# A TensorE loop that was written out, rolled into a hardware loop, with the value products moved behind the second half

## The chip, the cores and the metric

The kernel runs on one core of one Trainium2 chip. The metric is the device time of one execution in microseconds, the median of several runs.

## What is computed

A decoder of two layers on one sequence of 2048 tokens with 256 channels. The change touches the first block only: self-attention with 16 heads of 16 channels, whose softmax works on scores rounded to bfloat16.

```
qkv = (xs @ qkv_w.T)                       # xs: convolved input, 2048 x 256
q, k, v = heads of 16 channels, bfloat16   # 16 heads, 2048 x 16 each
scores = einsum('bhqd,bhkd->bhqk', q, k) / 4
attn = softmax(scores, axis=-1)
o = einsum('bhqk,bhkd->bhqd', attn, v)
x = layernorm(x + o @ out_w.T)
...                                        # cross-attention, a mixture of 16 experts,
...                                        # causal attention, cross-attention, routed FFN
```

## The kernel before

The program is written engine by engine. Each engine has one stream of instructions and the engines order their work by semaphores; `wait_ge(s, v)` holds an engine's stream until semaphore `s` has reached `v`. The stages stand one after another with a barrier between them. The change is in the second part of `l0_attention_heads`, which computes the 16 heads.

A step is 128 queries of one head against all 2048 keys, so there are NS = 256 steps, 16 per head. The keys are taken in two halves of 1024. Step n does this:

- TensorE, `scores` (line 250): for each half two products of 512 columns into the PSUM tile `pS[half]`. There is one such tile per half, so the scores of a half wait until VectorE has read those of the step before (`s_rd`).
- VectorE, `rounded` (line 300): one instruction of 128x1024 per half rounds the scores to bfloat16 into `rows` and takes the row maximum. Between these come small operations: `maximum` (306), `negated` (310), and at every second step `sums` (315), `recip` (319) and `quotients` (323), which divide the finished outputs of the steps n-7 and n-6.
- GpSimd (line 361): subtracts the maximum from `rows`, in halves.
- TensorE, `transposes` (line 261): eight 128x128 transposes per half into `pP[half]`. They wait for GpSimd (`s_df`) and for ScalarE having emptied the tile (`s_ex`).
- ScalarE (line 372): exponential of 128x1024 from `pP[half]` into `prT`.
- TensorE, `values` (line 271): 16 products of 17 columns (16 channels and a column of ones, for the sums), accumulated in `pO`. They wait for ScalarE (`s_ex`) and, for every second step, for VectorE having read `pO` (`s_oc`).

TensorE works ahead: in step n it issues the scores of n+3, the transposes of n and the values of n-2. Its order before the change is, for each half: scores, transposes, eight of the 16 value products. VectorE, GpSimd and ScalarE already run 244 of the 256 steps in a hardware loop (`run`, the loop at line 235: eight steps written out, 61 iterations of four steps, four steps written out). TensorE has all 256 steps written out in its stream.

Where a stream is in a hardware loop, a wait's value and an operand's address depend on the loop variable and stand in registers. The profile shows the instructions that compute them as ALU_OP (one operation) and FUSED_REGOPS (several at once), and the jump back as COMPARE_BRANCH. TensorE has such loops in later stages: the mixture of experts (line 2094, eight iterations, two experts each, one operand at a register address at line 2120, wait values by the helper at line 46), and the routing of the last block (line 2255, 50 iterations of one product).

Of the kernel before, what the change touches and what calls it, by code (L numbers as in the profile page):

```python
# [13 lines left out]
P = 128  # L14
T = 2048
# [59 lines left out]
def l0_attention_heads(nc, A, G, sems):  # L75
# [5 lines left out]
    H, HD = 16, 16  # L81
    with ExitStack() as ctx:
# [3 lines left out]
        v1 = m.sb("v1", [P, NT, 16, HD + 1], BF16)  # L86
# [85 lines left out]
        qT = m.sb("qT", [P, H * T], BF16)  # L172
        kT = m.sb("kT", [P, H * T], BF16)
# [39 lines left out]
        with ExitStack() as c2:  # L213
            m2 = Mem(nc, c2, sems)
            NS = H * 16
            NU = 4
            rows = [m2.sb(f"rows{i}", [P, T], BF16) for i in range(NU)]
            prT = [m2.sb(f"prT{i}", [P, 16, P], BF16) for i in range(NU)]
# [5 lines left out]
            pS = [m2.ps(f"pS{i}", [P, 1024]) for i in range(2)]  # L224
# [6 lines left out]
            def run(eng, step):  # L231

                for n in range(2 * NU):
                    step(n, n % NU)
                with eng.Fori(2, NS // NU - 1) as b:
                    for u in range(NU):
                        step(b * NU + u, u)
                for n in range(NS - NU, NS):
                    step(n, n % NU)

            with nc.Block() as block:
                @block.tensor
                def _(pe_):
                    def scores(n, half):

                        if n >= 1:
                            pe_.wait_ge(s_rd, 2 * (n - 1) + half + 1)
                        for a in range(2):
                            k0 = n // 16 * T + half * 1024 + a * 512
                            mm = nc.tensor.matmul(pS[half][:, a * 512:(a + 1) * 512], qT[:, n * P:(n + 1) * P],  # L250
                                                  kT[:, k0:k0 + 512], start=True, stop=True)
                        mm.then_inc(s_sc, 1)

                    def transposes(n, u, half):
                        pe_.wait_ge(s_df, 2 * n + half + 1)

                        if n >= 1:
                            pe_.wait_ge(s_ex, 2 * (n - 1) + half + 1)
                        for k in range(8):
                            kt = half * 8 + k  # L260
                            mm = nc.tensor.transpose(pP[half][:, k, :], rows[u][:, kt * P:(kt + 1) * P],  # L261
                                                     G.ident_b[:, :])
                        mm.then_inc(s_tp, 1)

                    def values(n, u, part):
                        if part == 0:
                            pe_.wait_ge(s_ex, 2 * n + 2)
                            if u % 2 == 0 and n >= 4:
                                pe_.wait_ge(s_oc, n - 2)
                        for kt in range(8 * part, 8 * part + 8):  # L270
                            mm = nc.tensor.matmul(pO[u // 2][:, u % 2, :], prT[u][:, kt, :], v1[:, n // 16, kt, :],
                                                  start=(kt == 0), stop=(kt == 15))
                        if part == 1:
                            mm.then_inc(s_o, 1)

                    def step(n, u):
                        for half in range(2):
                            if n + 3 < NS:
                                scores(n + 3, half)
                            transposes(n, u, half)  # L280
                            if n >= 2:
                                values(n - 2, (u - 2) % NU, half)

                    pe_.wait_ge(s_one, 1)
                    for n in range(3):
                        scores(n, 0)
                        scores(n, 1)
                    for n in range(NS):
                        step(n, n % NU)
                    for n in (NS - 2, NS - 1):  # L290
                        for part in range(2):
                            values(n, n % NU, part)

                @block.vector
                def _(dve):
                    def rounded(n, u, half):

                        wait(dve, s_tp, 2 * (n - NU) + 2, n - NU)
                        dve.wait_ge(s_sc, 2 * n + half + 1)
                        nc.vector.tensor_scalar(rows[u][:, half * 1024:(half + 1) * 1024], pS[half][:, :],  # L300
                                                1.0, None, ALU.mult, ALU.max,
                                                accum_out=mx[u][:, half:half + 1]).then_inc(s_rd, 1)

                    def maximum(n, u):
                        dve.wait_ge(s_rd, 2 * n + 2)
                        nc.vector.tensor_tensor(mb[u][:, :], mx[u][:, 0:1], mx[u][:, 1:2], ALU.max).then_inc(s_mx, 1)

                    def negated(n, u):
                        dve.wait_ge(s_mx, n + 1)
                        nc.vector.tensor_scalar(mn[u][:, :], mb[u][:, :], -1.0, None, ALU.mult).then_inc(s_mc, 1)  # L310

                    def sums(n, b):

                        dve.wait_ge(s_o, n + 2)
                        nc.vector.tensor_copy(sb_[b][:, :], pO[b][:, :, HD]).then_inc(s_sum, 2)

                    def recip(n, b):
                        dve.wait_ge(s_sum, n + 2)
                        nc.vector.reciprocal(rs[b][:, :], sb_[b][:, :]).then_inc(s_rc, 2)

                    def quotients(n, b):
                        dve.wait_ge(s_rc, n + 2)
                        nc.vector.tensor_tensor(o_nat[:, bass.ds(n % 16, 2), bass.ds((n // 16) * HD, HD)],
                                                pO[b][:, :, 0:HD],
                                                rs[b][:, :].unsqueeze(2).to_broadcast([P, 2, HD]), ALU.mult)\
                            .then_inc(s_oc, 2)

                    def step(n, u):

                        first = isinstance(n, int) and n == 0  # L330
                        outputs = u % 2 == 1 and (not isinstance(n, int) or n >= 7)
                        b = (u - 7) % NU // 2
                        if not first:
                            maximum(n - 1, (u - 1) % NU)
                        if outputs:
                            sums(n - 7, b)
                        rounded(n, u, 0)
                        if not first:
                            negated(n - 1, (u - 1) % NU)
                        if outputs:  # L340
                            recip(n - 7, b)
                        rounded(n, u, 1)
                        if outputs:
                            quotients(n - 7, b)

                    run(dve, step)
                    maximum(NS - 1, NU - 1)
                    negated(NS - 1, NU - 1)
                    for n in (NS - 6, NS - 4, NS - 2):
                        for part in (sums, recip, quotients):  # L350
                            part(n, n % NU // 2)

                @block.gpsimd
                def _(pool):
                    def step(n, u):
                        pool.wait_ge(s_mc, n + 1)

                        pool.sem_inc(s_go, 1)
                        for half in range(2):
                            r = rows[u][:, half * 1024:(half + 1) * 1024]  # L360
                            nc.gpsimd.tensor_scalar(r, r, mn[u][:, 0:1], 1.0, ALU.add, ALU.mult).then_inc(s_df, 1)  # L361

                    run(pool, step)

                @block.scalar
                def _(act):
                    def step(n, u):

                        wait(act, s_o, n - NU + 1, n - NU)
                        for half in range(2):  # L370
                            act.wait_ge(s_tp, 2 * n + half + 1)
                            nc.scalar.activation(prT[u][:, half * 8:(half + 1) * 8, :], pP[half][:, :, :], ACT.Exp,  # L372
                                                 scale=1.0 / HD ** 0.5).then_inc(s_ex, 1)

                    run(act, step)


def wait(eng, sem, value, step):

    if not isinstance(step, int) or step >= 0:  # L380
        eng.wait_ge(sem, value)
# [2158 lines left out]
```

## Time and profile before

| | us |
|---|---|
| median of 3 runs | 4276.42 (4263.0 to 4279.28) |
| the profiled execution | 4276.42 |
| its span, first to last instruction | 4274.4 |
| TensorE / VectorE / ScalarE / GpSimd busy | 3500.5 / 2457.6 / 1754.6 / 1590.0 |

The busy time of an engine is that of its data path. Instructions that its queue handles alone (registers, branches, semaphores) are not in it. PE is TensorE, PEld its weight loads, DVE is VectorE, ACT ScalarE, POOL GpSimd; a q behind a name (PEldq) marks a record of the engine's queue.

### The profile page before, as it was taken

To read this page: it belongs to the slowest core of one execution; us is meant where nothing else is said; L and a number is where in the kernel's file an instruction comes from. 1 tells how busy PE (TensorE), PEld (TensorE's weight loads), DVE (VectorE), ACT (ScalarE), POOL (GpSimd) and SP (SyncE) were. 2 spreads that over 40 slices of the span, in tenths; PEclk is the share of its full clock that TensorE was granted. 3 is DMA by queue.
4 is the path that set the end of the run, shared out by engine and by line. 5 is a ranking of instruction groups with operands and counts; after the bars stand their busy time and mean duration, and the time that the engine had idled before them with its cause. 6 is when DMAs were issued, how large, how long until landed. Compare 5 with 4: busy or idle time off the path is not lost. (4 is left out here: it accounts for less than half of the span.)

```text
span 4274.4 us, 63286 instructions
## 1 busy us (share of the span) xinstructions
PE 3500.5 (82%) x23430; PEld 1992.9 (47%) x23609; DVE 2457.6 (57%) x5577; ACT 1754.6 (41%) x2220; POOL 1590.0 (37%) x1049
## 2 busy tenths in 40 slices
PE   7888888889999999999771374788888888898268
PEld 4666666635455455555350263344543333334235
DVE  2999999826566666666327402223277577762352
ACT  2777777723444444444301121111235455553230
POOL 1787887606787778778700021000100000000000
PEclk9999999989999999999985686898879799986579
DMA  0000000000000000000021453000121112100010
GB/s 30 2 2 2 2 2 2 24 24 3 11 11 8 11 11 11 8 11 8 20 80 42 113 173 90 32 1 1 25 23 14 14 14 25 17 1 3 1 33 20
DMA packets 80335, 98.35 MB, mean 23 GB/s; under 512 B 24341, under 2 KB 64024, under 8 KB 78681
## 3 DMA queue, kind: packets, MB, share of 16 engines
q1 hardware_dynamic: 77018, 90.51, 8.3%
q0 software_dynamic: 3072, 4.34, 0.5%
q8 instruction: 183, 3.00, 0.3%
q14 instruction: 62, 0.51, 0.0%
HBM read 66.29 MB, written 16.93 MB: 19 GB/s over the span
## 5 line engine op out<-in xcount | busy, mean ns | idle before, releaser
L1273 DVE TENSOR_REDUCE x0hm<-x0pM 128x1 f32<-128x400 f32 (+1 forms) x1024 | 524.0, 564 | 239.7 <-PE x0pM L1189 239.6
L300 DVE TENSOR_SCALAR_CACHE_REDUCE rows<-pS 128x1024 bf16<-128x1024 f32 x512 | 621.8, 1217 | 18.1 <-PE pS L250 1.7
L361 POOL TENSOR_SCALAR rows<-rows,mn 128x1024 bf16<-128x1024 bf16 x512 | 567.8, 1122 | 145.2 <-DVE mn L310 145.2
L1650 DVE TENSOR_REDUCE x1hm<-x1pM 128x1 f32<-128x400 f32 (+1 forms) x1024 | 513.5, 567 | 162.7 <-PE x1pM L1564 162.5
L372 ACT ACTIVATE prT<-pP 128x1024 bf16<-128x1024 bf16 x512 | 524.0, 1025 | 189.6 <-PE pP L261 189.2
L1729 ACT ACTIVATE x1pr<-x1pST 128x1024 f32<-128x1024 f32 (+1 forms) x416 | 405.1, 1021 | 347.7 <-PE x1pST L1595 347.5
L1158 POOL TENSOR_TENSOR x0acc<-x0acc,x0pr 128x1024 f32<-128x1024 f32 (+1 forms) x176 | 419.6, 2384 | 110.5 <-ACT x0pr L1360 92.7
L1158 POOL TENSOR_TENSOR x0acc<-x0acc,o_nat 128x1024 f32<-128x1024 f32 (+1 forms) x176 | 419.7, 2385 | 62.5 <-ACT o_nat L1360 42.1
L1564 PE MATMUL x1pM<-x1sk,x1sq 64*128 64x400 f32 (+1 forms) x1024 | 344.0, 426 | 66.9 <-DVE x1hm L1650 43.6
L250 PE MATMUL pS<-kT,qT 128*128 128x512 bf16 x855 | 273.3, 386 | 117.5 <-DVE rows L300 104.7
L1360 ACT ACTIVATE o_nat<-x0pST 128x1024 f32<-128x1024 f32 (+1 forms) x208 | 213.2, 1025 | 299.2 <-PE x0pST L1223 297.3
L1360 ACT ACTIVATE x0pr<-x0pST 128x1024 f32<-128x1024 f32 (+1 forms) x208 | 213.1, 1025 | 284.5 <-PE x0pST L1223 284.4
L261 PEld LDWEIGHTS pP<-ident_b,rows 128*128 128x128 bf16 x4096 | 271.6, 98 | 121.6 <-issue 1.6
L2246 POOL MEMSET f_tri<- 128x128 f32 x1 | 0.2, 210 | 870.1 <-POOLq L586 870.1
L261 PE MATMUL pP<-ident_b,rows 128*128 128x128 bf16 x4096 | 312.7, 219 | 1.0 <-POOL rows L361 0.5
L1189 PE MATMUL x0pM<-x0kh,x0qh 64*128 64x400 f32 (+1 forms) x1024 | 275.8, 393 | 7.1 <-DVE x0ql L1267 1.1
L1564 PEld LDWEIGHTS x1pM<-x1sk,x1sq 64*128 64x128 f32 x1024 | 167.7, 200 | 219.0 <-DVE x1hm L1650 181.9
L1609 PE MATMUL x1pO<-x1pr,x1v 128*32 128x512 f32 (+1 forms) x1664 | 238.7, 647 | 14.1 <-ACT x1oc L1736 13.5
L1223 PE MATMUL x0pST<-x0qh,x0kh 64*128 64x512 f32 (+1 forms) x832 | 223.8, 450 | 0.0
L1189 PEld LDWEIGHTS x0pM<-x0kh,x0qh 64*128 64x128 f32 x1024 | 148.5, 188 | 139.9 <-issue 63.8
L1235 PE MATMUL x0pO<-x0pr,x0v 128*64 128x512 f32 (+1 forms) x832 | 211.6, 606 | 0.1
L1235 PE MATMUL x0pO<-o_nat,x0v 128*64 128x512 f32 (+1 forms) x832 | 211.4, 606 | 0.0
(349 smaller groups left out, 5432.7 us busy)
## 6 DMA issues: line engine op xcount, KB each, us to landing
m_w<-in_moe_w1T SPq DMA_DIRECT2D x16, 1024.0 KB, 4.9
m_w<-in_moe_w2T SPq DMA_DIRECT2D x16, 1024.0 KB, 5.4
heads_d<-x0on SPq DMA_DIRECT2D x32, 256.0 KB, 2.4
x0ooT<-heads_d SPq DMA_DIRECT2D x4, 2048.0 KB, 17.7
x1sq<-x1qh SPq DMA_DIRECT2D x32, 128.0 KB, 4.8
x1sk<-x1kh SPq DMA_DIRECT2D x32, 100.1 KB, 3.6
rows_d<-m_xr SPq DMA_DIRECT2D x1, 2176.0 KB, 7.8
acc_d<-m_zero SPq DMA_DIRECT2D x1, 2056.0 KB, 9.1
```

The lines of the kernel that those rows point to most:

```text
L261: mm = nc.tensor.transpose(pP[half][:, k, :], rows[u][:, kt * P:(kt + 1) * P], G.ident_b[:, :])
L300: nc.vector.tensor_scalar(rows[u][:, half * 1024:(half + 1) * 1024], pS[half][:, :], 1.0, None, ALU.mult, ALU.max, accum_out=mx[u][:, half ...
L361: nc.gpsimd.tensor_scalar(r, r, mn[u][:, 0:1], 1.0, ALU.add, ALU.mult).then_inc(s_df, 1)
L372: nc.scalar.activation(prT[u][:, half * 8:(half + 1) * 8, :], pP[half][:, :, :], ACT.Exp, scale=1.0 / HD ** 0.5).then_inc(s_ex, 1)
L1158: nc.gpsimd.tensor_tensor(total[0:r, :, :], total[0:r, :, :], pr[n % NP][0:r, :, :], ALU.add)\
L1189: filled(nc.tensor.matmul(bank(name)[:, 0:w], qh[g % 3][half, t * P:(t + 1) * P], kh[g // 4 % 2][half, c0:c0 + w], start=True, stop=True), ...
L1235: mm = nc.tensor.matmul(pO[64 * a:64 * a + 64, :], v_all[0:r, kt, c:c + HD], pr[n % NP][0:r, a, :], start=(kt == 0), stop=(kt == NK - 1))
L1273: emptied(nc.vector.tensor_reduce(hm[g % 2][:, a, t, i % 8 // 2:i % 8 // 2 + 1], bank(name)[:, 0:w], AX.X, ALU.max, negate=True), name)
L1360: nc.scalar.activation(pr[n % NP][0:r, :, :], pST[n % 2][0:r, :, :], ACT.Exp, scale=HD ** -0.5)\
L1564: filled(nc.tensor.matmul(bank(name)[:, 0:w], q[part, c:c + P], k[part, c0:c0 + w], start=True, stop=True), name)
L1650: emptied(nc.vector.tensor_reduce(hm[u % 2][:, a, t, i % 8 // 2:i % 8 // 2 + 1], bank(name)[:, 0:w], AX.X, ALU.max, negate=True), name)
L1729: nc.scalar.activation(pr[step % 3][0:r, g::2, :], pST[n % 2][0:r, :, :], ACT.Exp, scale=HD ** -0.5).then_inc(s_ex, 1)
```

## The change

TensorE's stream in this stage goes through the same `run` as the others': eight steps written out, a loop of 61 iterations of four steps, four steps written out. Inside the loop the step number n is an expression of the loop variable, so that addresses (`bass.ds(...)`) and wait values are computed in registers. The helper `wait` (line 378) waits where its last argument is not a negative number. The 16 value products of step n-2 now stand together, after the transposes of the second half; before, eight stood after each half. `vv` is `v1` seen as one row of columns, so that one register holds the offset.

```diff
                     def scores(n, half):
-                        if n >= 1:
-                            pe_.wait_ge(s_rd, 2 * (n - 1) + half + 1)
+                        wait(pe_, s_rd, 2 * (n - 1) + half + 1, n - 1)
                         for a in range(2):
-                            k0 = n // 16 * T + half * 1024 + a * 512
-                            mm = nc.tensor.matmul(pS[half][:, a * 512:(a + 1) * 512], qT[:, n * P:(n + 1) * P],
-                                                  kT[:, k0:k0 + 512], start=True, stop=True)
+                            mm = nc.tensor.matmul(
+                                pS[half][:, a * 512:(a + 1) * 512], qT[:, bass.ds(n * P, P)],
+                                kT[:, bass.ds((n // 16) * T + half * 1024 + a * 512, 512)],
+                                start=True, stop=True)
                         mm.then_inc(s_sc, 1)
 
                     def transposes(n, u, half):
                         pe_.wait_ge(s_df, 2 * n + half + 1)
-                        if n >= 1:
-                            pe_.wait_ge(s_ex, 2 * (n - 1) + half + 1)
+                        wait(pe_, s_ex, 2 * (n - 1) + half + 1, n - 1)
...
-                    def values(n, u, part):
-                        if part == 0:
-                            pe_.wait_ge(s_ex, 2 * n + 2)
-                            if u % 2 == 0 and n >= 4:
-                                pe_.wait_ge(s_oc, n - 2)
-                        for kt in range(8 * part, 8 * part + 8):
-                            mm = nc.tensor.matmul(pO[u // 2][:, u % 2, :], prT[u][:, kt, :], v1[:, n // 16, kt, :],
+                    def values(n, u):
+                        pe_.wait_ge(s_ex, 2 * n + 2)
+                        if u % 2 == 0:
+                            wait(pe_, s_oc, n - 2, n - 4)
+                        for kt in range(16):
+                            mm = nc.tensor.matmul(pO[u // 2][:, u % 2, :], prT[u][:, kt, :],
+                                                  vv[:, bass.ds((n // 16) * 16 * (HD + 1) + kt * (HD + 1), HD + 1)],
                                                   start=(kt == 0), stop=(kt == 15))
-                        if part == 1:
-                            mm.then_inc(s_o, 1)
+                        mm.then_inc(s_o, 1)
 
                     def step(n, u):
+                        ahead = not isinstance(n, int) or n + 3 < NS
                         for half in range(2):
-                            if n + 3 < NS:
+                            if ahead:
                                 scores(n + 3, half)
                             transposes(n, u, half)
-                            if n >= 2:
-                                values(n - 2, (u - 2) % NU, half)
+                        if not isinstance(n, int) or n >= 2:
+                            values(n - 2, (u - 2) % NU)
...
-                    for n in range(NS):
-                        step(n, n % NU)
-                    for n in (NS - 2, NS - 1):
-                        for part in range(2):
-                            values(n, n % NU, part)
+                    run(pe_, step)
+                    values(NS - 2, (NS - 2) % NU)
+                    values(NS - 1, (NS - 1) % NU)
```

## Rows read from the trace of the kernel before

**Rows 1.** The page, part 2: busy tenths in 40 slices of the span.
```profile
PE   7888888889999999999771374788888888898268
...
DVE  2999999826566666666327402223277577762352
```

**Rows 2.** Head stage: us; PE, PEld, DVE, ACT, POOL busy (records), clock, DMA share, GB/s.
```profile
130.00:830.00 700.00, 586.21 (x8946) 459.50 (x9112) 678.79 (x1897) 519.91 (x509) 561.45 (x508) 1.00 0.01 2
```

**Rows 3.** Waits, 130 to 830 us: total us, times, longest us.
```profile
PE pS L250 <- DVE rows L300: 102.3, 288, 0.6
```

**Rows 4.** Line 235, the loops: durations min/median/max ns, first and last start us.
```profile
L235 DVEq FUSED_REGOPS  x61: 84/85/92, 141.1 to 806.8; - x61
...
L235 ACTq ALU_OP  x61: 35/35/35, 159.9 to 824.6; - x61
L235 ACTq COMPARE_BRANCH  x61: 40/45/45, 160.0 to 824.7; - x61
```

**Rows 5.** Timeline of one half step, TensorE and VectorE: start us, us.
```profile
501.11 0.60 PE L250 MATMUL pS<-kT,qT 128*128 128x512 bf16 x2 [0.36 <-DVE rows L300]
...
501.56 0.61 PE L261 MATMUL pP<-ident_b,rows 128*128 128x128 bf16 x8
501.95 0.31 PEld L271 LDWEIGHTS pO<-v,prT 128*128 128x128 bf16 x8
502.00 0.35 PE L271 MATMUL pO<-v,prT 128*128 128x17 bf16 x8
...
502.38 0.11 PEld L250 LDWEIGHTS pS<-kT,qT 128*128 128x128 bf16 x2
502.61 1.23 DVE L300 TENSOR_SCALAR_CACHE_REDUCE rows<-pS 128x1024 bf16<-128x1024 f32 x1
```

**Rows 6.** TensorE's queue at lines 2120, 46 (2415 to 2421 us) and 2094.
```profile
L2120 PEld LDWEIGHTS m_pE<-m_b,ones x32: 181/182/184, 2422.0 to 2621.4; 1*128 1x128 f32 x32
...
L2120 PEldq FUSED_REGOPS  x16: 55/55/66, 2419.9 to 2619.2; - x16
...
L46 PEldq ALU_OP  x8: 32/32/39, 2416.3 to 2419.6; - x8
...
L2094 PEldq COMPARE_BRANCH  x8: 76/208/241, 2429.2 to 2619.4; - x8
```

**Rows 7.** Single iterations: lines 2120 and 2094 (2428 to 2430 us), 2255 (4000 to 4002 us).
```profile
L2120 PEldq FUSED_REGOPS  x1: 55/55/55, 2428.9 to 2428.9; - x1
...
L2094 PEldq ALU_OP  x1: 32/32/32, 2429.1 to 2429.1; - x1
L2094 PEldq COMPARE_BRANCH  x1: 241/241/241, 2429.2 to 2429.2; - x1
L2094 PEldq FUSED_REGOPS  x1: 56/56/56, 2429.5 to 2429.5; - x1
...
L2255 PEldq ALU_OP  x1: 36/36/36, 4000.7 to 4000.7; - x1
L2255 PEldq COMPARE_BRANCH  x1: 207/207/207, 4000.8 to 4000.8; - x1
```

**Rows 8.** Line 323, VectorE's queue: the address with modulo and division.
```profile
L323 DVEq FUSED_REGOPS  x183: 53/267/269, 146.6 to 817.1; - x183
```

**Rows 9.** DMA: instruction packets of 130 to 830 and 2409 to 2620 us; a landing.
```profile
q8 instruction: 74, 1.21, 0.7%
...
q8 instruction: 1, 0.02, 0.0%
...
heads_d<-x0on SPq DMA_DIRECT2D x32, 256.0 KB, 2.4
```

**Rows 10.** Windows of later stretches, columns as in rows 2.
```profile
2409.00:2620.00 211.00, 151.73 (x825) 130.59 (x826) 17.16 (x78) 46.84 (x136) 41.03 (x43) 0.81 0.58 178
...
2570.00:2580.00 10.00, 5.55 (x25) 5.15 (x26) 0.49 (x2) 1.05 (x4) 2.38 (x4) 0.52 0.42 125
...
3970.00:4060.00 90.00, 25.79 (x88) 22.02 (x88) 30.15 (x176) 25.15 (x132) 0.00 (x0) 0.50 0.00 0
```

More of the change, by code:

```diff
@@ L263, in transposes @@
                         mm.then_inc(s_tp, 1)
-                    def values(n, u, part):
-                        if part == 0:
-                            pe_.wait_ge(s_ex, 2 * n + 2)
-                            if u % 2 == 0 and n >= 4:
-                                pe_.wait_ge(s_oc, n - 2)
-                        for kt in range(8 * part, 8 * part + 8):
-                            mm = nc.tensor.matmul(pO[u // 2][:, u % 2, :], prT[u][:, kt, :], v1[:, n // 16, kt, :],
+                    def values(n, u):
[5 more added lines that the diff above has]
+                                                  vv[:, bass.ds((n // 16) * 16 * (HD + 1) + kt * (HD + 1), HD + 1)],
                                                   start=(kt == 0), stop=(kt == 15))
-                        if part == 1:
-                            mm.then_inc(s_o, 1)
+                        mm.then_inc(s_o, 1)
                     def step(n, u):
+                        ahead = not isinstance(n, int) or n + 3 < NS
                         for half in range(2):
-                            if n + 3 < NS:
+                            if ahead:
                                 scores(n + 3, half)
                             transposes(n, u, half)
-                            if n >= 2:
-                                values(n - 2, (u - 2) % NU, half)
+                        if not isinstance(n, int) or n >= 2:
+                            values(n - 2, (u - 2) % NU)
+                    vv = v1[:, :, :, :].rearrange("p t c n -> p (t c n)")
                     pe_.wait_ge(s_one, 1)
```

## The prediction

> **What bounds the kernel now.** The page comes first: TensorE is the busiest engine over the whole span (table above), but slices 2 to 7, where the change lies, show VectorE at 9 and TensorE at 8 [rows 1]. The window of the head stage [rows 2] settles it: in 700 us VectorE is busy 678.8 us (97%), TensorE 586.2 (84%), at granted clock 1.00. The longest wait of TensorE in the stage is for VectorE's `rows` (line 300), 102.3 us in 288 pieces [rows 3], and VectorE's own idle time, 21 us in all, leaves no room for a wait on TensorE: VectorE sets the pace, TensorE has air. The pace is in the register rows of line 235 [rows 4]: VectorE's loop opens 61 times, first at 141.1 and last at 806.8 us, so 665.7 / 60 = 11.095 us per iteration of four steps, **2.774 us per step**.
>
> The timeline of a step [rows 5] shows how much air. In one half TensorE loads for the scores at 501.11, begins the transposes at 501.56 and the values at 502.00, and is through at 502.35: 1.24 us, tail included. The next half starts at 502.38. So it is 2.48 of 2.77 us by records.
>
> That counts the array. What the change puts on TensorE is work for its *queue*, which those rows do not count as busy. I therefore read the queue's own records of lines where the kernel has such work today [rows 6 to 8].
>
> **The change, part by part.**
>
> *The order.* Today 8 value products follow each half's transposes; then all 16 follow the second half. This alone I price at nothing. The scores of a half are done about 0.9 us before VectorE starts on them (501.71 against 502.61, [rows 5]); the first half of the next step can come later by one run of 8 values, 0.35 us, which leaves over 0.5. The cover would have to shrink by that 0.5 before anything showed. The results of the values come half a step later; VectorE reads them at step n-7 and ScalarE waits for n-4, while they are issued at n-2, so there is a step to spare.
>
> *The loop.* 244 of 256 steps (61 iterations of four) become a loop with addresses and wait values in registers. Matmuls stay the same in number and shape. What is added is the register instructions, counted from the source with today's loops as the pattern. Line 2120, the only TensorE matmul with a register address inside a repeated loop, has one FUSED_REGOPS for each of its 16 executions [rows 6]; the eight waits of line 46 with a loop value have one ALU_OP each [rows 6]. So per step: 16 for the values (each `kt` has its own offset), 5 for the scores (four matmuls; the first has two addresses and a division, too much for one), and 7.5 for the wait values (two scores, four for the transposes, one and a half for the values). That is **28.5 per step**, and three per iteration for the loop itself.
>
> *The price of one.* By its record it is 32 to 56 ns (FUSED_REGOPS 55 and 56, ALU_OP 32 and 36) [rows 6, 7]. But record is not occupancy. In [rows 7] the ALU_OP at 2429.1 lasts 32 ns and the branch behind it starts at 2429.2; the same 0.1 us stands between them in the iteration at 4000.7, though nothing lies between the two. The branch at 2429.2 lasts 241 ns and the next register instruction starts at 2429.5; FUSED_REGOPS of line 2120 starts at 2428.9 and the ALU_OP behind it, after one matmul, at 2429.1. So one register instruction takes some 0.10 us from start to start, 0.06 over its record. ScalarE's loop prints 0.1 between the same two at both ends (159.9 and 160.0, 824.6 and 824.7, [rows 4]). The print is to 0.1, so each distance alone is uncertain by as much. The bounds are 0.05 (the record alone) and 0.13 (2428.9 to 2429.1, with rounding); I take 0.115 where a matmul hangs on it and 0.10 for a wait value, nearer the upper end, since each pair read shows the gap.
> The Trainium skill (Perfetto Trace Analysis, section "Sequencer-only Instruction (DRAIN, etc)") says that the profiler reports only the execution of such an instruction, and neither fetch and decode before it nor the update behind it; by the record alone the sum below would be under 2.77 us and the change free, by the start-to-start distances it is not. The trace's distances agree with the page.
>
> *Divisions.* `n // 16` stands once for the scores and once for the values. VectorE's FUSED_REGOPS of line 323, with a modulo and a division, takes 267 ns [rows 8], that of line 235, without, 85 [rows 4]: (267 - 85) / 2 = 0.09 us each. Bounds are 0 and 0.18.
>
> *The loop's end.* ALU_OP 0.10, COMPARE_BRANCH 0.208 to 0.241 plus 0.06, first FUSED_REGOPS 0.11: 0.48 us per iteration [rows 6, 7], 0.12 per step.
>
> *The matmuls' own passage through the queue.* 8 weight loads of values pass in 0.31 us [rows 5], so a pair takes 0.04 at most. For values and scores it is inside the 0.115; for the 16 transposes it is 0 to 0.6, and I take 0.2, because the 0.13 above holds a whole matmul and hardly exceeds the pair without one.
>
> *The sum per step, in the queue:* 16 x 0.115 + 5 x 0.115 + 7.5 x 0.10 + 2 x 0.09 + 0.12 + 0.2 = 1.84 + 0.575 + 0.75 + 0.18 + 0.12 + 0.2 = **3.67 us**. An engine's queue is one stream, and I take it that nothing in it passes a wait, so this work cannot be saved up while TensorE waits. It exceeds VectorE's 2.774 and TensorE's array time; the queue becomes the bound and everything else waits for it. All 36 products' array time fits beneath it, in bursts. The loss is (3.67 - 2.774) x 244 = 0.896 x 244 = 218.6 us. The profiled execution took 4276.42 us (span 4274.4), which is also the median of the runs shown: 4276.4 + 218.6 = **4495 us**. Other stages are untouched.
>
> *Instruction transport* falls: 74 packets, 1.21 MB, in the stage [rows 9]. At a DMA share of 0.01 it delays nothing today, so its removal gains nothing.
>
> **The rivals.**
>
> *A. The register work is hidden: no change.* If an instruction costs its record alone, the sum is 28.5 x 0.05 + 0.18 + 0.08 + 0.2 = 1.9 us, below 2.774, and the time stays at 4276. For it: GpSimd, VectorE and ScalarE already run such loops in this stage at no visible cost, and FUSED_REGOPS of line 2120 runs at 2419.9, 2.1 us ahead of its matmul at 2422.0 [rows 6], so the queue does run ahead. Against it: running ahead helps only as long as the throughput suffices, and those engines have one to four register instructions per microsecond-long operation. The point from which it decides: (2.774 - 0.18 - 0.12 - 0.2) / 28.5 = 0.080 us each. Under that it is true, over it every 10 ns costs 0.285 us a step, 70 us in all.
>
> *B. TensorE's clock falls too.* The stage runs at clock 1.00 with the array busy 84% [rows 2]. In two later stretches, one with 25.8 us of TensorE work in 90 and one with 5.6 in 10, the granted clock is 0.50 and 0.52, the level of 1.2 GHz [rows 10]. After the change it would be busy some 2.2 to 2.5 of 3.67 us, and hardly in the long run of values. At half speed the scores and transposes of a step take 2 x 2 x (0.45 + 0.44) = 3.56 us (start to start, [rows 5]) and 16 values, as an estimate from their 0.31 us for eight, 0.8: 4.36 us, the array sets the pace, (4.36 - 2.774) x 244 = 387, 4663 us. Against it: no idle stretch inside the new step would be much longer than 0.1 us, and at 84% busy the clock never fell in 700 us.
>
> *C. The jump back has to fetch its instructions.* The stage's 18,058 matrix records and their waits are 1.21 MB [rows 2, 9], some 65 bytes each; the loop's body, about 405 instructions, is 26 KB, more than one instruction packet (1.21 MB / 74 = 16.4 KB). The nearest transfer lands in 2.4 us [rows 9]. Unhidden once in each of 61 iterations it adds 146 us: 4641 us. Against it: the loop at line 2094, some 223 instructions (1651 records over eight iterations, [rows 10], and 17 in the queue) or 14.5 KB, ran in 211 us with one packet on the queue that carries most instructions [rows 9] and a branch of 0.24 us. That body is smaller than a packet, so the row does not decide.
> The Trainium skill (Runtime: NRT & Kernel Launch, section "Instruction fetch mechanics") says that a taken branch whose target is outside the two pages at hand has to wait for a fetch; it also gives TensorE 128 KiB of instruction memory, into which this body fits. That no fetch stall shows at line 2094 agrees with both; no row has a body this size.
>
> *D. Faster.* Only the order could do it: the second half's scores come 0.35 us sooner. VectorE is 97% busy, so at most 3% of 677 us, 20 us: 4256.
>
> **How the numbers follow.** My case 0.63, A 0.15, B 0.11, C 0.08, D 0.03. The main case's own range, from steps of 3.25 to 4.1 us, is 4393 to 4600. With B and C inside, and below it the stretch down to where the queue only just outweighs VectorE, the range is **4300 to 4670**; it leaves out A, D and sums at the upper bounds (28.5 x 0.13 + 0.36 + 0.12 + 0.6 = 4.8 us per step, 4770), about 2 in 10. About 0.5%, 21 us, is what a measurement of this kernel can tell from no change: A and most of D are within it, B, C and my case slower: faster 0.02, same 0.16, slower 0.82.
>
> **What the profile after would show.** VectorE's loop opens about every 14.7 us, not 11.1. VectorE's busy share in the stage falls to about 73%, and a wait of some 200 us for `pS` (line of the scores) appears that is absent today; TensorE's wait for `rows` all but goes. TensorE's queue has about 7,100 register records in this stage, and value matmuls stand 0.11 to 0.13 us apart instead of packed. The clock stays at 1.00. I am wrong if these records number well below 20 per step (offsets folded into the instructions), or if they stand closer than 0.08 us: then A. A stall of microseconds at each branch means C; matmul records that double in length mean B.

## The result, and the profile after

| | before | after |
|---|---|---|
| median, us (4 runs each, side by side) | 4274.3 (4263.0 to 4279.28) | 4459.43 (4454.3 to 4464.01) |
| the profiled execution, us | 4276.42 | 4444.53 |

The ratio is 1.0436, 95% interval 1.0412 to 1.0461: 185 us slower, where the prediction said 218.6 (4495 us, range 4300 to 4670).

The page of the kernel after, part 2, busy tenths in 40 slices (now of 4442.5 us, so 111 us each), answers to [rows 1]:

```profile
PE   7888888888999999999967157478889888888368
...
DVE  2877777772566665666632820232257667772352
```

VectorE's 9s in the head stage are now 7s and the stage is a slice longer. TensorE stays at 8 and 9: its tenths alone would not tell that its queue has become the bound. The window of the head stage, with the columns of [rows 2], in which 180 us more are needed for the same work:

```profile
130.00:1010.00 880.00, 770.29 (x8938) 608.57 (x9060) 683.16 (x1890) 489.86 (x506) 558.95 (x506) 1.00 0.00 0
```

VectorE is busy for 683 us as before (679), now 78% of the window instead of 97%. TensorE's busy time rises from 586 to 770 us although its products are the same: products that stand apart fill more time with their records (the timeline below shows 16 of them in 1.47 us, where [rows 5] has eight in 0.35). The share of busy time is therefore no sign here that the array became the bound. The waits of the same window (columns of [rows 3]):

```profile
ACT prT L371 <- PE pP L260: 398.6, 260, 8.7
POOL rows L360 <- DVE mn L309: 321.1, 253, 1.6
DVE rows L299 <- PE pS L248: 188.6, 244, 1.1
PEld pS L248 <- issue: 100.5, 245, 0.7
PE pS L248 <- DVE rows L299: 70.2, 135, 0.9
PE pS L248 <- issue: 39.3, 122, 0.9
```

The third line is the new one that matters: once per step of the loop (244 times) VectorE waits for scores, 188.6 us together, which is the size of the loss. The fourth and the last hint at its cause: "issue" means that TensorE was idle with nothing in the profile to wait for. I read it as the array waiting for its own queue; the experiments test that.

The loop rows of line 235, which answer to [rows 4]:

```profile
L235 DVEq FUSED_REGOPS  x61: 84/85/92, 141.4 to 983.0; - x61
...
L235 PEldq FUSED_REGOPS  x61: 68/68/79, 148.9 to 993.8; - x61
...
L235 PEldq COMPARE_BRANCH  x61: 83/215/252, 164.0 to 1007.6; - x61
```

TensorE's loop opens 61 times in 844.9 us: 14.08 us per iteration, **3.520 us per step** against 2.774 before, and (3.520 - 2.774) x 244 = 182 us. The loss lies here. (The two profiled executions differ by only 168 us, since the stages behind the loop took some 14 us less in the second; executions of the kernel before differ among themselves by 16 us.)

What fills that step is in the records of TensorE's queue in the loop, line by line (last of the three durations is the longest, in ns); line 270 is the values, 248 the scores, 255, 265 and 380 the wait values:

```profile
L248 PEldq FUSED_REGOPS  x1220: 42/46/138, 149.5 to 1005.1; - x175
L255 PEldq FUSED_REGOPS  x122: 42/46/51, 149.9 to 998.0; - x122
L255 PEldq ALU_OP  x122: 32/32/32, 150.9 to 998.6; - x122
L265 PEldq FUSED_REGOPS  x61: 46/46/46, 151.1 to 995.2; - x61
L270 PEldq FUSED_REGOPS  x3904: 46/46/112, 151.3 to 1007.4; - x196
...
L380 PEldq ALU_OP  x366: 32/32/39, 150.2 to 1004.9; - x183
L380 PEldq FUSED_REGOPS  x244: 42/42/51, 150.1 to 1004.3; - x122
```

Divided by 244 steps: 16 for the values, 5 for the scores, 3.75 for the wait values. With the three of the loop itself per iteration they are 6,222. One step's values, read at their own line:

```profile
L270 PEldq FUSED_REGOPS  x16: 46/46/108, 605.2 to 607.2; - x16
```

The 16 register instructions spread over 2.0 us, while their records sum to 15 x 46 ns and one of 108, 0.8 us. In this step and the seven behind it the first and the last stand 1.9 to 2.0 us apart, so 0.13 us from start to start.

And the timeline of the same step, which answers to [rows 5]:

```profile
604.90 1.22 DVE L299 TENSOR_SCALAR_CACHE_REDUCE rows<-pS 128x1024 bf16<-128x1024 f32 x1 [0.94 <-PE pS L248]
605.15 0.59 PE L248 MATMUL pS<-kT,qT 128*128 x2
...
605.58 0.61 PE L260 MATMUL pP<-ident_b,rows 128*128 128x128 bf16 x8
605.97 1.43 PEld L270 LDWEIGHTS pO<-v,prT 128*128 128x128 bf16 x16
606.03 1.47 PE L270 MATMUL pO<-v,prT 128*128 x16
...
607.92 0.38 PE L248 MATMUL pS<-kT,qT 128*128 x1 [0.43 <-issue]
...
608.34 1.23 DVE L299 TENSOR_SCALAR_CACHE_REDUCE rows<-pS 128x1024 bf16<-128x1024 f32 x1 [0.58 <-PE pS L248]
```

The first register instruction of the values starts at 605.2, their first product only at 606.03: the queue works ahead while the array is on scores and transposes, but not far enough. The scores behind the values stand in the same queue and come late: at 607.92, with TensorE idle for 0.43 us before them, and VectorE stands still for 0.58 us until it has them. Behind the values of the step before it had stood still for 0.94 us, until 604.90.

### The profile page after: what moved, and what is told of

Its sections match the earlier page's. It is cut to its first block and busy times, and to the rows that moved or that the text cites. A ratio compares the mean times of both kernels' runs of the same rounds, so it can differ in the third digit from the quotient of the medians.

```text
span 4442.5 us, 69368 instructions
## 1 busy us (share of the span) xinstructions
PE 3672.3 (83%) x23472; PEld 2137.8 (48%) x23609; DVE 2462.4 (55%) x5577; ACT 1727.3 (39%) x2220; POOL 1589.2 (36%) x1049
## 5 line engine op out<-in xcount | busy, mean ns | idle before, releaser
L360 POOL TENSOR_SCALAR rows<-rows,mn 128x1024 bf16<-128x1024 bf16 x512 | 567.2, 1122 | 327.7 <-DVE mn L309 327.7
L371 ACT ACTIVATE prT<-pP 128x1024 bf16<-128x1024 bf16 x512 | 497.1, 1021 | 398.8 <-PE pP L260 398.6
L1563 PE MATMUL x1pM<-x1sk,x1sq 64*128 64x400 f32 (+1 forms) x1024 | 341.9, 423 | 67.1 <-DVE x1hm L1649 42.8
L248 PE MATMUL pS<-kT,qT 128*128 (+1 forms) x897 | 278.7, 381 | 115.3 <-DVE rows L299 74.2
L270 PE MATMUL pO<-v,prT 128*128 (+1 forms) x4096 | 353.5, 177 | 0.5 <-ACT prT L371 0.4
L270 PEld LDWEIGHTS pO<-v,prT 128*128 128x128 bf16 x4096 | 278.1, 96 | 65.9 <-ACT prT L371 0.5
```

The costliest lines, as they stand in the source:

```text
L1563: filled(nc.tensor.matmul(bank(name)[:, 0:w], q[part, c:c + P], k[part, c0:c0 + w], start=True, stop=True), name)
```

## The experiments

All times are medians beside runs of the kernel before on the same chip.

### The order alone, the rolling alone

The stream written out as before, with the values after the second half:

```diff
-                            if n >= 2:
-                                values(n - 2, (u - 2) % NU, half)
+                        if n >= 2:
+                            values(n - 2, (u - 2) % NU, 0)
+                            values(n - 2, (u - 2) % NU, 1)
```

> Unrolled as before, only the order changed: all 16 value products after the second half's transposes. Theory (the queue's register work is the loss): no change, 4274 us, since the scores still lie 0.5 us ahead of VectorE. Rival (the order: the scores stand behind 16 products, VectorE starves): most of the loss appears without any loop, towards 4459 us.

Measured: 4275.53 against 4272.21 us, ratio 1.0003 (0.999 to 1.0016).

The loop with the old order, eight values after each half:

```diff
...
                             transposes(n, u, half)
-                        if not isinstance(n, int) or n >= 2:
-                            values(n - 2, (u - 2) % NU)
+                            if not isinstance(n, int) or n >= 2:
+                                values(n - 2, (u - 2) % NU, half)
...
```

> Rolled into the loop with register addresses, the old order kept (8 value products behind each half). Theory: the same number of register instructions per step, so the same sum, 3.52 us a step as after the change, 4459 us within 20. Rival (order): back at 4274 us.

Measured: 4451.98 us, ratio 1.0413 (1.0378 to 1.0447). So the order costs nothing, and the loop costs all of it. The loop row of this kernel:

```profile
L235 PEldq FUSED_REGOPS  x61: 68/68/79, 147.7 to 994.0; - x61
```

(994.0 - 147.7) / 240 = 3.526 us per step, as in the kernel after (3.520). VectorE's wait for `pS` is only 73.9 us in this profile's head stage (130 to 1010 us), and its busy time 799.9 instead of 683.2. Most of the difference stands in the records of `maximum` (200 to 800 us), 650 ns where the kernel after has 162:

```profile
L307 DVE TENSOR_TENSOR mb<-mx 128x1 bf16<-128x1 f32 x171 | 111.2, 650 | 3.0
```

Why they are longer is not shown. Of two kernels with the same loss, one shows it mostly as a wait and the other mostly as busy time.

### A dose of register addresses

The kernel after, in which the products from kt = K on read the values of head 0 at a fixed address (their output is then another one for heads 1 to 15). Everything else of the loop stays: number and shape of products, weight loads, waits, branch.

```diff
-                                                  vv[:, bass.ds((n // 16) * 16 * (HD + 1) + kt * (HD + 1), HD + 1)],
+                                                  vv[:, bass.ds((n // 16) * 16 * (HD + 1) + kt * (HD + 1), HD + 1)]
+                                                  if kt < K else v1[:, 0, kt, :],
```

All 16 fixed (K = 0):

> The changed kernel, but all 16 value products read head 0's columns at a fixed address: the choice of the head is left out there, the products keep their number and shape. The loop, its jump back and the scores' and waits' register work stay. Theory: 16 register instructions of 0.124 us each and one division go, the queue's sum falls from 3.52 to 1.5 us, under VectorE's 2.774, so 4274 us. Rival (the jump back, or fetching the loop's instructions, costs 3 us per iteration): nearly all of the 4459 us stays.

Measured: 4275.34 against 4272.21 us, ratio 1.0005 (0.9989 to 1.0021). Four fixed (K = 12):

> As the changed kernel, with the last 4 of the 16 value products at head 0's fixed addresses (the head's choice left out for these). Theory: 4 x 0.11 to 0.124 us less per step, still above VectorE, so 244 x 0.44 to 0.50 = 107 to 121 us less: 4338 to 4352 us. Rival (the loop itself costs): 4459 us. Rival (only some threshold of queue depth counts): either 4459 or 4274, nothing between.

Measured: 4329.86 us, ratio 1.012 (1.0091 to 1.015), 8 us less than the lower end of what was expected. Eight fixed (K = 8):

> As the changed kernel, with 8 of the 16 value products at head 0's fixed addresses (the head's choice left out for these). Theory: the queue's sum falls by 8 x 0.124 = 0.99 to 2.53 us, just under VectorE's 2.774: 4274 us, at most 20 over it where the bursts don't fit. If every register instruction cost in proportion without a floor: 4459 - 8 x 0.124 x 244 = 4217 us, below the kernel before.

Measured: 4275.34 against 4268.12 us, ratio 1.0019 (1.0001 to 1.0038). The loop rows of the three, in the order of the text:

```profile
L235 PEldq FUSED_REGOPS  x61: 68/68/79, 148.5 to 813.9; - x61
```

```profile
L235 PEldq FUSED_REGOPS  x61: 68/68/79, 148.9 to 871.7; - x61
```

```profile
L235 PEldq FUSED_REGOPS  x61: 68/68/79, 149.5 to 815.3; - x61
```

Per step these are 2.773, 3.012 and 2.774 us. Four register addresses fewer take 3.520 - 3.012 = 0.508 us off a step: **0.127 us each** (the start-to-start distance of 0.13 us above agrees; the medians' ratios give (1.0436 - 1.012) x 4272 / 976 = 0.138, with their intervals about 0.12 to 0.155). Eight fewer would bring the queue to 3.520 - 8 x 0.127 = 2.50 us, under VectorE's 2.774, and VectorE's pace is what is measured. What is priced is an address as a whole, the register instruction together with its product taking its operand from a register; no run separates the two. The loop with its branch, its wait values and the scores' addresses costs nothing as long as the queue's sum stays under VectorE's pace. With four fixed, VectorE's wait is still there and shorter (200 to 800 us):

```profile
DVE rows L300 <- PE pS L248: 55.3, 150, 0.4
```

### The jump back

Sixteen steps per iteration, 14 iterations, the first and last 16 steps written out. The body is four times as long.

```diff
-                    run(pe_, step)
+                    for n in range(16):
+                        step(n, n % NU)
+                    with pe_.Fori(1, NS // 16 - 1) as b:
+                        for k in range(16):
+                            step(b * 16 + k, k % NU)
+                    for n in range(NS - 16, NS):
+                        step(n, n % NU)
```

> TensorE's loop with 16 steps per iteration: 14 jumps back instead of 61, a body of some 1,600 instructions (100 KB) instead of 26 KB, 224 steps in the loop instead of 244, the same register work per step. Theory: 20 steps fewer at 0.75 us and the loop's own 0.1 us a step gone for the rest: 4459 - 15 - 22 = 4422 us. Rival (cost per jump back): the loss of 185 us falls to a quarter, 4320 us. Rival (fetch of a body that doesn't fit): above 4422 and instruction packets in every iteration.

Measured: 4405.36 against 4268.12 us, ratio 1.0324 (1.0302 to 1.0347). The loop's rows, and below them the instruction packets of 170 to 930 us:

```profile
L291 PEldq FUSED_REGOPS  x14: 68/68/79, 171.9 to 865.3; - x14
...
L291 PEldq COMPARE_BRANCH  x14: 83/215/252, 227.8 to 918.1; - x14
```

```profile
q8 instruction: 8, 0.13, 0.1%
```

693.4 / 13 / 16 = 3.334 us per step, 0.186 less than with four steps per iteration. A quarter of the jumps leaves most of the loss in place (137 us of 185), so the jump was not its main cause. The expectation had 4422 us, as it took the register work per step to stay the same. It does not: the queue has 23.63 register records per step with the loop's own, against 25.5. Of wait values there are 2.44 instead of 3.75, of the loop's own 0.19 instead of 0.75; 16 and 5 for values and scores are unchanged. 0.186 / 1.87 = 0.10 us for each of them on average, the branch among them. With the prediction's 0.48 us per iteration for the loop's own, 0.09 us a step of this is the loop's, and a wait value is left with an estimated 0.07 us.

In the kernel after the jump can also be read directly. The first branch starts at 164.0 us (above), and the first instruction of the next iteration at 164.3 (149 to 1008 us); in 130 to 1010 us came four instruction packets on the queue that had brought 74 before:

```profile
L235 PEldq FUSED_REGOPS  x60: 68/68/79, 164.3 to 993.8; - x60
```

```profile
q8 instruction: 4, 0.07, 0.0%
```

In the sixteen-step kernel the 14 passes through a body of an estimated 100 KB (16 steps of about 100 instructions, at the prediction's 65 bytes each) brought eight packets of 16 KB, so it was not fetched again at each jump.
The Trainium skill (Runtime: NRT & Kernel Launch, section "Instruction fetch mechanics") warns that a taken branch outside the two pages of 16 KiB at hand waits for a fetch, and gives TensorE 128 KiB. The eight packets agree with a body that stays in that memory. The jump back of this body goes further than two such pages, and the fetch of which the page warns is not seen: here the measurement decides. No run here shows a body that does not fit.

### A version that keeps the loop

ScalarE copies the current head's 272 value columns into a fixed tile `vh[u // 2]` once in two steps, and TensorE reads the values there. The computation is complete; the copy, too, has a register address, but one for 32 products.

```diff
...
+                            pe_.wait_ge(s_vc, n + 2)
...
-                                                  vv[:, bass.ds((n // 16) * 16 * (HD + 1) + kt * (HD + 1), HD + 1)],
+                                                  vh[u // 2][:, kt, :],
...
+                        if u % 2 == 1:
+                            nc.scalar.activation(vh[u // 2][:, :, :].rearrange("p c n -> p (c n)"),
+                                                 vv[:, bass.ds((n // 16) * 16 * (HD + 1), 16 * (HD + 1))],
+                                                 ACT.Copy).then_inc(s_vc, 2)
```

> The changed kernel, rolled, computing everything: ScalarE copies the head's 16x17 value columns into one of two fixed tiles, once per two steps (one small instruction, 272 columns, an estimated 0.3 us beside its 2.05 of 2.77 us per step), and the value products read fixed addresses. 16 register instructions per step go, half a wait comes. Theory: the queue's sum is 3.52 - 16 x 0.124 = 1.54 us plus 0.06, VectorE sets the pace, 4274 us, within 0.5% of the kernel before. Rival (a loop on TensorE costs as such): well above. Against it: ScalarE's copy delays the exponentials.

Measured: 4276.52 against 4273.14 us, ratio 1.0003 (0.9987 to 1.0018). The copy as a group of instructions, 200 to 700 us (count, then busy us, mean ns, idle before):

```profile
L371 ACT ACTIVATE vh<-v 128x272 bf16 x90 | 37.9, 421 | 0.0
```

A copy of 421 ns on an engine with room replaces 32 register instructions of 0.127 us, 4.1 us of TensorE's queue. The loss of 185 us is gone with the loop kept. This settles the cause from the other side: it was the queue's register work, of which the addresses of the values are the largest part and enough to take it over VectorE's pace.

### Less work for VectorE

VectorE sets the pace before the change and in the staged loop, so its small operations were the next thing to try. `maximum` and `negated` become one, in a stream written out as before; in the first try the two halves' maxima `mx` are bfloat16, their maximum stays positive and GpSimd subtracts it.

```diff
...
-                        nc.vector.tensor_tensor(mb[u][:, :], mx[u][:, 0:1], mx[u][:, 1:2], ALU.max).then_inc(s_mx, 1)
+                        nc.vector.tensor_tensor(mn[u][:, :], mx[u][:, 0:1], mx[u][:, 1:2], ALU.max).then_inc(s_mc, 1)
...
-                            nc.gpsimd.tensor_scalar(r, r, mn[u][:, 0:1], 1.0, ALU.add, ALU.mult).then_inc(s_df, 1)
+                            nc.gpsimd.tensor_scalar(r, r, mn[u][:, 0:1], 1.0, ALU.subtract, ALU.mult).then_inc(s_df, 1)
```

> The kernel before with one small VectorE operation per step less: the halves' maxima are kept in bfloat16, their maximum goes straight to GpSimd, which subtracts instead of adding the negated value. VectorE sets the pace there, so each step should lose the 0.065 us between the accumulator read and the next small operation: 256 x 0.065 = 17 us, 4257 us. If VectorE did not set the pace: no change.

Measured: 5448.25 against 4268.12 us, ratio 1.2761 (1.2737 to 1.2786), a clear miss. The same with the quotients moved from VectorE to ScalarE (two activations of 128x16 with a scale per partition):

> As v1_onemax, and the division of the outputs moves from VectorE to ScalarE, which is idle a quarter of the stage: two small scaled copies per two steps there, one operation less per two steps on VectorE (0.08 to 0.12 us): another 10 to 15 us, 4244 us. Against it: ScalarE's two copies, if they take over 0.7 us per two steps with the chain behind them, would delay the exponentials.

Measured: 5448.62 us, ratio 1.2766 (1.2743 to 1.279). Both have one cause, shown by GpSimd's group and by the window (200 to 700 us) of the first (the second has 3702 ns in the same group):

```profile
L353 POOL TENSOR_SCALAR rows<-rows,mn 128x1024 bf16<-128x1024 bf16 x137 | 504.2, 3703 | 0.0
```

```profile
200.00:700.00 500.00, 275.05 (x2403) 162.70 (x2448) 187.83 (x442) 138.81 (x136) 500.00 (x137) 0.50 0.00 1
```

The subtraction takes 3703 ns where the addition takes 1122 (line 360 after). Two per step are 7.4 us on GpSimd, which has no idle time in the window, so it sets the pace; TensorE's granted clock falls to 0.50, the level of 1.2 GHz, with TensorE waiting for GpSimd. So the negation goes into VectorE's one operation, and GpSimd adds again:

```diff
...
-                        nc.vector.tensor_tensor(mb[u][:, :], mx[u][:, 0:1], mx[u][:, 1:2], ALU.max).then_inc(s_mx, 1)
+                        nc.vector.tensor_scalar(mn[u][:, :], mx[u][:, 0:1], mx[u][:, 1:2], -1.0, ALU.max, ALU.mult).then_inc(s_mc, 1)
...
```

> As v1_onemax, but VectorE's one small operation takes maximum and sign together and GpSimd adds again. Theory for v1_onemax: GpSimd's instruction went from 1122 to 3703 ns because of its operation (subtract in place of add), not because of the bfloat16 maxima or the order of the semaphores. Then it is back at 1122 ns here, VectorE sets the pace with 0.065 us less per step, and the time is 4257 us. Rival (the earlier start of GpSimd makes it and VectorE collide on memory): it stays near 5448 us.

Measured: 4255.4 against 4275.22 us, ratio 0.9948 (0.9934 to 0.9963). GpSimd's group of the same window is back at 1122 ns, with the bfloat16 maxima and the single operation kept, so the 3703 came from the subtraction:

```profile
L353 POOL TENSOR_SCALAR rows<-rows,mn 128x1024 bf16<-128x1024 bf16 x369 | 409.2, 1122 | 91.1 <-DVE mn L305 91.1
```

With the quotients on ScalarE as well:

```diff
...
+                            mm = nc.scalar.activation(
+                                o_nat[:, bass.ds(n % 16 + k, 1), bass.ds((n // 16) * HD, HD)].rearrange("p a d -> p (a d)"),
+                                pO[b][:, k, 0:HD], ACT.Copy, scale=rs[b][:, k:k + 1])
...
```

> As v3_negmax, with the division of the outputs on ScalarE (as in v2_act). If VectorE sets the pace, 0.08 to 0.12 us per two steps less again: 10 to 15 us under v3_negmax, 4244 us. If ScalarE's place in the chain delays the transposes: at or above v3_negmax.

Measured: 4258.32 us, ratio 0.9964 (0.995 to 0.9977): no further gain, a miss. VectorE's timeline in the two kernels, first with the quotients, then without, tells why:

```profile
602.39 0.09 DVE L299 DVE_READ_ACCUMULATOR rows<-pS 128x1 bf16 x1
602.39 0.18 DVE L318 TENSOR_TENSOR o_nat<-pO,rs 128x32 f32 x1
602.51 0.21 DVE L305 TENSOR_SCALAR mn<-mx 128x1 f32<-128x1 bf16 x1
602.75 1.23 DVE L299 TENSOR_SCALAR_CACHE_REDUCE rows<-pS 128x1024 bf16<-128x1024 f32 x1
```

```profile
601.96 0.09 DVE L299 DVE_READ_ACCUMULATOR rows<-pS 128x1 bf16 x1
602.08 0.21 DVE L305 TENSOR_SCALAR mn<-mx 128x1 f32<-128x1 bf16 x1
602.33 1.22 DVE L299 TENSOR_SCALAR_CACHE_REDUCE rows<-pS 128x1024 bf16<-128x1024 f32 x1
```

The maximum starts 0.12 us behind the read of the accumulator that it needs, with the quotients between them or with nothing. They stood in a gap that VectorE has anyway, and its loop takes 2.715 us per step with them and 2.713 without.

The staged loop with the one maximum:

> r1_staged with VectorE's single small operation of v3_negmax. Theory: VectorE sets the pace in both, so it is 17 us under r1_staged, 4257 us, as v3_negmax with its TensorE stream written out: the loop then costs nothing.

Measured: 4256.18 against 4273.14 us, ratio 0.9961 (0.9943 to 0.9979). This one and the written-out one (0.9948) are faster than both kernels of the case; the gain is VectorE's 2.774 - 2.715 = 0.059 us per step, 14.4 us in the loop (the medians differ by 17 and 20 us).

## Why the prediction held, and where its sum was off

**The bound.** That VectorE set the pace at 2.774 us and that only TensorE's queue could overtake it was right: every variant whose queue came under 2.774 runs at VectorE's pace, within 0.002 us per step (all fixed, eight fixed, staged, order alone).

**The order.** Priced at nothing, measured at nothing (1.0003).

**The price of a value address**: 0.115 us predicted, 0.127 measured. For the 16 this is 2.03 us instead of 1.84, the term that was too small, by 0.19 us a step or 46 us. The reading behind it held: the record of such an instruction, 46 ns, is not what it occupies. That the number came so near is partly luck. In [rows 7] it was taken from single distances printed to 0.1 us: one printed 0.1 can be anything up to 0.2, and 2428.9 to 2429.1 can be 0.1 to 0.3, so the upper bound of 0.13 does not come out of these rows. The dose of four addresses gives the price over 240 steps.
The Trainium skill (Perfetto Trace Analysis, section "Sequencer-only Instruction (DRAIN, etc)") says that the profiler leaves out fetch and decode before, and the update behind, such an instruction; 0.127 us against a record of 46 ns agrees.

**The count.** 28.5 per step was predicted, 24.75 found. Values (16) and scores (5) are as predicted; of wait values there are 3.75 and not 7.5. The pattern of the loop at line 2094, one ALU_OP per wait, doesn't carry over: here half of the wait values were made without an instruction of their own. Why, is not shown. At the predicted 0.10 us each that is 0.375 us a step too much, 92 us. This is the largest error in the sum. The price itself was not measured alone: the sixteen-step body gives 0.10 us as an average with the loop's own instructions, and 0.07 as an estimate without them.

**The rest.** Divisions: a record with one is 108 to 113 ns instead of 46, 0.06 us and not the 0.09 taken from VectorE's queue, so 0.06 us too much for the two. The branch's record, 215 ns in the median, is inside the 0.208 to 0.241 taken. With these and 0.127 for the scores' five as well, the sum is 2.03 + 0.635 + 0.375 + 0.12 + 0.12 + 0.2 = 3.48 us, 0.04 under the measured 3.520. That is no proof of each term. The transposes' passage (0.2) was not measured by itself, and the price of a single score address or wait value wasn't either. The sum also has nothing for the times in which TensorE waits for VectorE, though that wait is still 70.2 us in the window, up to 0.29 us per step, so some term may be too high by as much. The dose is less touched by this: with four addresses fixed the same wait is 67.1 us (130 to 900 us).

So 3.67 was predicted for 3.520, since a count too high and a price too low partly cancelled: 218.6 us for 185.

**Rival A, hidden**: false; 0.127 is above its 0.080. It is what happens once eight addresses are gone. **Rival B, the clock**: false here, granted clock 1.00 over the 880 us with the array busy for 770. **Rival C, the jump back**: false, by the 0.3 us from branch to next iteration, the four packets and the sixteen-step body. **Rival D, faster by the order**: false.

**The signs named ahead.** VectorE's loop opens every 14.03 us ((983.0 - 141.4) / 60), not 14.7; its wait for `pS` is 188.6 us of some 200; its busy share is 78% instead of 73%, since a step is shorter than forecast and the window also holds steps outside the loop; the clock is as said. Two were off. TensorE's wait for `rows` was to all but go; it fell from 102.3 to 70.2 us. The queue's lateness is uneven within a step: by the timeline it catches up on scores and transposes, which have few register instructions, and TensorE still waits for VectorE in 135 places. And the value products don't stand 0.11 to 0.13 us apart: the 16 start within 1.3 us, about 0.09 apart, because their first register instructions are done 0.8 us ahead. The 0.13 us is seen in the register records of that step, 2.0 us for 15 distances. There are 6,222 register records in the loop, where about 7,100 were forecast.

## What to carry to other kernels

In a hardware loop each operand at a register address took about 0.127 us of TensorE's queue here, measured on products of 17 columns. Eight of these pass in 0.35 us when their addresses are fixed, and need about 1.0 us when they are not (8 x 0.127). Before rolling a stream, count the register instructions per step, multiply by 0.13 us for an address and 0.07 to 0.10 for a wait value, and compare with the pace of the engine that sets it; a busy share doesn't show this, and "issue" as the releaser of a wait does. If the sum is too high, have an engine with room copy the moving operand to a fixed tile: one register address then serves many products.

## What the runs showed of the hardware that was not expected

- GpSimd's `tensor_scalar` on 128x1024 bfloat16 with a scalar per partition takes 1122 ns with an addition first and 3703 ns with a subtraction first; negating the scalar ahead saves 2.6 us per instruction.
- On VectorE an operation of 128x32 (0.18 us by its record) between an accumulator's read and the operation that needs it was free, as that one starts 0.12 us later either way.
- TensorE's granted clock was 0.50 with its array busy in 275 of 500 us at steps of 7.4 us, and 1.00 in the kernel after, with 770 of 880 us busy.
